# The per-head normalisation of an attention stage: reciprocal square root as Ln and Exp, the gating product moved from GpSimd to VectorE, and the heads' order shifted by one

### Which function is being tuned?

```python
xn = _layernorm(x)                                   # x: 8 x 2048 x 2048
# attention, 16 heads of 128
q = relu(xn @ Wq) / sqrt(128); k = relu(xn @ Wk) / sqrt(128)
v = xn @ Wv;                   u = silu(xn @ Wu)
kv  = einsum('bhlk,bhlv->bhkv', k, v)
out = einsum('bhlk,bhkv->bhlv', q, kv)
out = out / maximum(norm(out / sqrt(128)), 1e-12) * u   # per token and head
s = out @ Wo
# feed-forward, 16 blocks of 512, the 4 best blocks of each token
g = silu(ffn(xn))
x = x + s * g
```

### What does the change do?

The root and reciprocal, Sqrt on ScalarE and a reciprocal on VectorE, become Ln and Exp with scale -0.5, both on ScalarE. The product with u is formed on VectorE in `attn_mms`, right after the copy from PSUM, and written to `osb`; the broadcast factor is then multiplied into `osb` in place, also on VectorE. GpSimd no longer computes in the head loop. `ssbc(h - 2)` is called after `attn_mms(h - 1)` instead of before `stage_qu(h)`, and the last `attn_mms` before the last two `ssbc`. Before the first load of the output stage, GpSimd waits for the end of the head loop on the three other engines.

```diff
@@ stage_qu
             if ng == 0 and h >= 2:
-                p.w("scalar", cG, o_done[h - 2])
+                p.w("scalar", cV, au_done[h - 2])
@@ attn_mms
             p.e("vector", lambda e, ng=ng, sl=sl, par=par: e.tensor_copy(attnsb[par][:, ng * 512:(ng + 1) * 512], ap_[sl][:]), inc=cV)
             attn_evac[ng] = p.v(cV)
+            p.e("vector", lambda e, h=h, ng=ng, par=par: e.tensor_tensor(out=osb[:, h * L + ng * 512: h * L + (ng + 1) * 512], in0=attnsb[par][:, ng * 512:(ng + 1) * 512], in1=utsb[par][:, ng * 512:(ng + 1) * 512], op=OP.mult), inc=cV)
+        au_done[h] = p.v(cV)
@@ ssbc
             p.w("scalar", cV, ts_done)
-            p.e("scalar", lambda e, ng=ng: e.activation(out=srow2[0:1, 0:512], in_=srow[0:1, 0:512], func=AF.Sqrt), inc=cS)
-            sq2 = p.v(cS)
-            p.w("vector", cS, sq2)
-            p.e("vector", lambda e, ng=ng: e.reciprocal(out=srow[0:1, 0:512], in_=srow2[0:1, 0:512]), inc=cV)
-            rec_done = p.v(cV)
-            p.w("tensor", cV, rec_done)
+            p.e("scalar", lambda e: e.activation(out=srow2[0:1, 0:512], in_=srow[0:1, 0:512], func=AF.Ln), inc=cS)
+            p.e("scalar", lambda e: e.activation(out=srow[0:1, 0:512], in_=srow2[0:1, 0:512], func=AF.Exp, scale=-0.5), inc=cS)
+            rec_done = p.v(cS)
+            p.w("tensor", cS, rec_done)
...
-            p.e("vector", lambda e, ng=ng, sl=sl, par=par: e.tensor_tensor(out=tmp512[:], in0=attnsb[par][:, ng * 512:(ng + 1) * 512], in1=bcp[sl][:], op=OP.mult), inc=cV)
+            p.e("vector", lambda e, h=h, ng=ng, sl=sl: e.tensor_tensor(out=osb[:, h * L + ng * 512: h * L + (ng + 1) * 512], in0=osb[:, h * L + ng * 512: h * L + (ng + 1) * 512], in1=bcp[sl][:], op=OP.mult), inc=cV)
             omul1[ng] = p.v(cV)
-            p.w("gpsimd", cV, omul1[ng])
-            p.e("gpsimd", lambda e, h=h, ng=ng, par=par: e.tensor_tensor(out=osb[:, h * L + ng * 512: h * L + (ng + 1) * 512], in0=tmp512[:], in1=utsb[par][:, ng * 512:(ng + 1) * 512], op=OP.mult), inc=cG)
-            p.w("vector", cG, p.v(cG))
-        o_done[h] = p.v(cG)
+        o_done[h] = p.v(cV)
@@ the loop over heads
     for h in range(NH):
-        if h >= 2:
-            ssbc(h - 2)
         stage_qu(h)
         if h >= 1:
             attn_mms(h - 1)
+        if h >= 2:
+            ssbc(h - 2)
+    attn_mms(NH - 1)
     ssbc(NH - 2)
-    attn_mms(NH - 1)
     ssbc(NH - 1)
@@ before the output stage
+    p.w("gpsimd", cV, p2_end_V)
+    p.w("gpsimd", cS, p2_end_S)
+    p.w("gpsimd", cT, p2_end_T)
```

More of the change, by code:

```diff
@@ L503, in build @@
     o_done = {}
+    au_done = {}
     qu_done = {}
@@ L553, in attn_mms @@
         p.w("tensor", cS, qu_done[h])
+        au_done[h] = None
         for ng in range(4):
@@ L609, in build @@
             attn_mms(h - 1)
+        if h >= 2:
+            ssbc(h - 2)
+    attn_mms(NH - 1)
     ssbc(NH - 2)
-    attn_mms(NH - 1)
     ssbc(NH - 1)
-    o_all = p.v(cG)
+    p2_end_V = p.v(cV)
+    p2_end_S = p.v(cS)
+    p2_end_T = p.v(cT)
     p2.close()
```

### Where does the old version spend its time?

The page is one execution under the profiler, slowest core; times in us unless marked ns, Lnnn a source line. Parts: engine busy times, 40 slices in busy tenths (PEclk is TensorE's granted clock), DMA queues, the critical chain, the costliest instruction groups (busy, mean ns, idle before and its releaser), DMA issues.

```text
span 6975.4 us, 48930 instructions; the slowest of 8 cores (6862.4 to 6975.4 us)
## 1 busy us (share of the span) xinstructions
PE 3781.2 (54%) x15250; PEld 1526.8 (22%) x15250; DVE 1147.1 (16%) x1750; ACT 1345.1 (19%) x1923; POOL 481.4 (7%) x747
## 2 busy tenths in 40 slices
PE   2223767766666667566666766654443444434444
PEld 1111333322222222222222222221111111111111
DVE  3332000011111111111101111102213223131000
ACT  2222111122222222222222222221111111110000
POOL 0000000000000000000000000000000000002222
PEclk9999889988888888788878777765665665656776
DMA  1001111122233222323222222220000000002333
GB/s 38 31 31 55 49 49 43 52 87 79 85 91 96 80 76 83 112 85 97 92 83 79 82 76 79 85 72 24 12 24 21 16 24 12 24 12 82 104 101 100
DMA packets 154604, 439.64 MB, mean 63 GB/s; under 512 B 23232, under 2 KB 23232, under 8 KB 150256
## 3 DMA queue, kind: packets, MB, share of 16 engines
q1 hardware_dynamic: 101376, 251.70, 11.9%
q0 software_dynamic: 50928, 184.75, 8.8%
q10 hardware_dynamic: 2048, 0.07, 0.0%
HBM read 402.82 MB, written 33.55 MB: 63 GB/s over the span
## 4 chain that ended last, share of the span: by engine, by line
PE 42%; DMA 25%; ACT 12%; DVE 9%; issue 9%; POOL 2%; ACTq 1%; DVEq 0%; POOLq 0%; SPq 0%
PE hps L424 15%; DMA w2ring<-w2t 13%; PE yps L457 7%; PE qp L532 4%; DMA gst<-gscr 4%; PE qp L541 4%; PE kp L323 3%; DVE srow L589 3%; PE vp L328 3%; ACT w2b L447 2%; ACT w1b L415 2%; ACT hm L428 2%; PE bcp L594 2%; DMA woring<-wo 2%; DMA wring<-wur 2%
## 5 line engine op out<-in xcount | busy, mean ns | idle before, releaser
L457 PE MATMUL yps<-w2b,hm 128*128 128x512 bf16 x4096 | 983.5, 407 | 719.5 <-ACT w2b L447 719.5
L424 PE MATMUL hps<-A,w1b 128*128 128x512 bf16 x4096 | 1072.9, 428 | 317.3 <-ACT w1b L415 317.3
L457 PEld LDWEIGHTS yps<-w2b,hm 128*128 128x128 bf16 x4096 | 420.9, 103 | 1282.0 <-issue 907.9
L424 PEld LDWEIGHTS hps<-A,w1b 128*128 128x128 bf16 x4096 | 431.7, 107 | 958.8 <-issue 650.7
L532 PE MATMUL qp<-A,wqb 128*128 128x512 bf16 x1024 | 287.8, 455 | 374.9 <-ACT wub L519 374.9
L652 PE MATMUL sps<-wob,osb 128*128 128x512 bf16 x1024 | 303.4, 465 | 344.7 <-ACT wob L638 204.6
L447 ACT CAST w2b<-w2ring 128x512 bf16<-128x512 f32 x512 | 316.2, 617 | 865.2 <-DMA w2ring<-w2t 859.2
L466 DVE TENSOR_TENSOR y_acc<-y_acc,yps 128x1024 f32<-128x1024 f32 x224 | 273.6, 1221 | 1210.5 <-PE yps L457 1210.5
L443 POOL DMA_DIRECT2D w2ring<-w2t x256 | 137.3, 536 | 3808.0 <-ACT w2b L447 3793.6
L594 PE MATMUL bcp<-srow,onesrfs 1*128 1x512 f32 x128 | 130.6, 1121 | 405.2 <-DVE srow L589 405.2
L432 DVE TENSOR_TENSOR hm<-hm,mbc 128x1024 bf16<-128x1024 bf16 x128 | 88.6, 692 | 1471.7 <-ACT hm L428 1471.7
(11 more groups left out here) (92 smaller groups left out, 2339.4 us busy)
## 6 DMA issues: line engine op xcount, KB each, us to landing
w1ring<-w1r SPq DMA_DIRECT2D x256, 512.0 KB, 4.8
w2ring<-w2t SPq DMA_DIRECT2D x256, 256.0 KB, 3.4
w2ring<-w2t POOLq DMA_DIRECT2D x256, 256.0 KB, 3.4
xtile<-x POOLq DMA_DIRECT2D x16, 1024.0 KB, 5.2
wring<-wk SPq DMA_DIRECT2D x64, 256.0 KB, 3.8
wring<-wv SPq DMA_DIRECT2D x64, 256.0 KB, 3.8
gscr<-y_acc POOLq DMA_DIRECT2D x16, 1024.0 KB, 8.1
wring<-wqr POOLq DMA_DIRECT2D x64, 256.0 KB, 3.4
```

Source lines behind the costliest of these rows:

```text
L424: p.e("tensor", lambda e, i=i, ii=ii, ng=ng, sl=sl, hf=hf, tok0=tok0: e.matmul(hps[sl][:, ng * 512:(ng + 1) * 512], w1b[hf][:, ii * 128:(i ...
L457: p.e("tensor", lambda e, t8=t8, jc=jc, fg=fg, fh=fh, sl=sl: e.matmul(yps[sl][:, fg * 512:(fg + 1) * 512], hm[:, jc * 1024 + t8 * 128: jc ...
```

### How fast was the old version?

| what | before |
|---|---|
| device time, median of 2 runs | 6999.84 us (6901.65 to 7098.04) |
| the profiled execution: its device time | 6977.63 us |
| the profiled execution: span of the slowest core | 6975.4 us |
| spans of all 8 cores | 6862.4 to 6975.4 us |
| busy: TensorE matmul, weight load | 3781.2 us (54%), 1526.8 us (22%) |
| busy: VectorE, ScalarE, GpSimd | 1147.1 us (16%), 1345.1 us (19%), 481.4 us (7%) |
| 5300 to 5700 us (head loop): TensorE matmul busy | 179.82 of 400 us |
| 5300 to 5700 us: VectorE, ScalarE, GpSimd busy | 100.60, 63.51, 29.64 us |
| 5300 to 5700 us: granted TensorE clock | 0.64 |

### Faster or slower?

Run time went down by 4.8%.

The kernel after takes 6605.3 us (median of 11 runs, 6566.66 to 6756.35), the kernel before 7031.83 us (median of 10 runs, 6884.03 to 7098.04). The ratio is 0.9524 with a 95% interval of 0.9483 to 0.9565; the medians also hold runs in which one die (four of the eight cores) had a lower granted clock, and the ratio leaves those out. In the profiled execution of before, the median matmul of the u projections took 435 ns on core 3, the slowest core, and 379 ns on core 7; in that of after it took 379 ns on all eight cores.

What follows compares the result with a forecast made beforehand. One serial chain per head was taken to bind the head loop. Saving 18.9 us a head, fourteen heads give 265 us and two tail heads some 27, together 290, for 6690 us, range 6590 to 6850.

Steps and rivals of the forecast that it cites:

- Ln and Exp: Normalisation blocks: replacing Sqrt and reciprocal cuts 4.40 us to some 1.65, saving about 2.7 us a block, 10.8 a head.
- the chain of one head: Head loop: projections, attention product, four normalisation blocks, weight loads and next head run serially; TensorE waits out each block.
- strongest way to a slower kernel: Head loop: extra table loads plus projections at the lower granted clock for good, about 300 us more, near 7130; slower 0.02.
- The table: ScalarE in the blocks: both functions assumed to share one table; if not, 113 more loads cost 145 us, time 6830.
- GpSimd's product: Between a head's blocks: without it three transitions save 0.9 to 1.35 us each, together 3.4 us a head.
- The handover to the next head: Last block to next head's first cast: two tiles loaded early let the cast follow Exp, 7.9 us new saving a head.
- The products on VectorE: Ahead of a head's blocks: four products move to VectorE at about 0.8 us each, costing 3.2 us a head.
- The sum: Per head in the loop: 10.8 + 3.4 + 7.9 - 3.2 = 18.9 us saved.
- two at the end: Tail heads, beside fourteen heads in the loop that save 265 us: some 27 us, together 290.

### Why was the prediction right, and where its terms differ?

The kernel became faster, 0.9524 of the time before (0.9483 to 0.9565), 6605.3 us where 6690 with a range of 6590 to 6850 was forecast. The main cause is that one serial chain per head in the head loop became about 20 us shorter. From the first projection matmul of head 0 to the first load of the output stage, called the stage below, core 7 took 1657.1 us before and 1344.8 after: 312.3 us less, where 290 were forecast. The hit is a narrow one: 6605.3 lies 15 us above the range's lower end, and four of the eleven runs of after lay below it. The saving was 22 us larger than forecast, and it was taken from a time that holds some 57 us of a lower clock on one core; both push the forecast above the measured time. Two parts bring the saving about. Ln and Exp put alone into the kernel before took the stage to 1470.6 us, 186.5 less. Moving the product with u from GpSimd to VectorE, with GpSimd free to issue the loads and the heads still in the old order, took it from there to 1338.1 us, another 132.5. Shifting the order of the heads, tested by putting the old order back, is worth nothing that can be measured: 1338.1 us in the old order against 1344.8 in the new, within the spread of the cores (1336.3 to 1352.8 over both kernels).

**What binds.** The prediction said that the chain of one head is paid in full, with TensorE idle in it. That held. TensorE's wait for the last weight cast ahead of the projections was 383.1 us in 16 heads on core 7 before and 270.7 after, and its wait ahead of the matmuls that broadcast one over the root, for the reciprocal before and for Exp after, fell from 405.2 to 181.7 us. The groups of instructions of core 7 in the head loop show it, with busy us and mean ns ahead of the last bar and the idle time and its releaser behind it. Before:

```profile
L532 PE MATMUL qp<-A,wqb 128*128 128x512 bf16 x1024 | 259.9, 421 | 383.1 <-ACT wub L519 383.1
...
L594 PE MATMUL bcp<-srow,onesrfs 1*128 1x512 f32 x128 | 130.5, 1120 | 405.2 <-DVE srow L589 405.2
```

And after:

```profile
L533 PE MATMUL qp<-A,wqb 128*128 128x512 bf16 x1024 | 261.6, 423 | 270.7 <-ACT wub L520 270.7
...
L596 PE MATMUL bcp<-srow,onesrfs 1*128 1x512 f32 x128 | 130.6, 1121 | 181.7 <-ACT srow L591 181.7
```

The two waits fell by 112.4 and 223.5 us. The waits ahead of the sums (183.4 to 196.9 us) and of the attention product (21.5 to 32.0 us) grew by 24.0 in net: VectorE now forms the products ahead of them, and GpSimd's no longer stands between the blocks. That leaves 311.9 of the 312.3 us. The projections themselves kept their time, 259.9 and 261.6 us, and so did all of TensorE's matmuls in the stage, 696.5 and 698.2 us busy, so the gain isn't one of the clock. The forecast's strongest way to a slower kernel, projections that stay at the lower granted clock, did not come about; its price of about 300 us came without a working, and no run shows it.

**Ln and Exp.** Forecast: 2.7 us per block. Measured on core 7 in a head's last block: from Sqrt to the broadcast matmul 4.38 us before, from Ln to it 1.60 after, 2.78 less. The stage with these two alone was 186.5 us shorter; 64 blocks of 2.78 are 178, and TensorE's wait ahead of the broadcasts fell by 178.6, from 405.2 to 226.6 us. Another 7.2 us came off its wait for the weight casts (383.1 to 375.9), which the forecast did not count.

**The table.** The forecast assumed that Ln and Exp share a table, and priced two tables at 145 us. The trace has 14 table loads of 1283 ns at Ln and none at Exp. The Trainium skill's page "ScalarE: Activation LUTs", section "Table sets: the hidden batching unit", states that ln followed by exp takes one load, because one set holds both; the trace agrees, 14 loads for 64 pairs.

**GpSimd's product.** Forecast: 3.4 us per head, since the product no longer holds the next block in the three transitions between blocks. From the first row of a head's first block to that of its fourth, core 7 took 35.31 us before and 22.82 after, 12.49 less; three times 2.78 belong to Ln and Exp, so 4.15 us to the product. The term was sized 0.7 us too small: from the broadcast matmul to the next VectorE row each transition became 1.34 or 1.43 us shorter, none as little as the 0.9 us that the forecast used as a lower bound.

**The handover to the next head.** Forecast: 7.9 us, beside the 2.7 of the last block's Ln and Exp. Measured from the last block's first row to the first cast: 13.27 us before and 2.26 after on core 7, 11.0 less, so 8.2 beside 2.78. With the loads of 13 heads held on GpSimd until VectorE had finished, and nothing else changed, the first cast came 9.50 us after that row and the stage lost 88.5 us, 6.8 in each of the 13: most of this term is the early loads.

**The products on VectorE.** Forecast: minus 3.2 us. From the first copy of the attention product to the first block's first row it is 8.32 us before and 11.51 after: minus 3.19. In the timeline of after the products stand in the chain, 0.8 us from one start to the next:

```profile
5373.45 0.69 DVE L563 COPY attnsb<-ap 128x512 f32<-128x512 f32 x1 [45.61 <-PE ap L560]
5374.25 0.69 DVE L565 TENSOR_TENSOR osb<-attnsb,utsb 128x512 bf16<-128x512 f32 x1
...
5375.04 0.69 DVE L563 COPY attnsb<-ap 128x512 f32<-128x512 f32 x1
```

**The sum.** 4 x 2.78 + 4.15 + 8.2 - 3.19 = 20.3 us a head against 18.9 forecast. From one head's first cast to the next it is 105.6 us before (5266.22 to 5371.79) and 85.3 after (5324.77 to 5410.06), a difference of 20.3. In the mean of all such stretches with blocks in them it is 105.2 us before, in 14 heads, and 85.0 after, in 13. The forecast counted 14 such heads and two at the end, 265 and some 27 us, the latter without a working. But in the new order the blocks of three heads stand at the end: 13 x 20.2 = 262 us belong to the heads between, and the other 50 of the 312.3 to the start of the stage and the three last heads. They were not taken apart further.

**What the forecast had wrong in its base.** It doesn't name the time that the 290 us are taken from; 6690 fits the profiled execution, 6977.63 us, whose slowest core was core 3 with a span of 6975.4 us. There the stage took 1714.2 us on core 3 (4597.1 to 6311.3) and 1657.1 on core 7. The u projections' median matmul was 435 ns on the one and 379 on the other, and the mean granted clock from 4650 to 6190 us was 0.62 and 0.65 of full speed. So the base carried some 57 us of a lower clock on core 3, which has nothing to do with the chain. The 400.6 us between the two profiled spans are these 57.1 and the 312.3, 33.4 us that core 3 of before came later to the stage than core 7 of after, less 2.2 behind the stage.

**What the forecast split wrongly.** It credited the last block's 2.7 us to Ln and Exp and the rest of the handover to the free GpSimd. That holds only in the order in which it was added up. With Sqrt and the reciprocal put back into the kernel after, the stage took 1470.5 us, 125.7 more and not 171 to 178: TensorE waited 179.5 us more ahead of the broadcasts, but 53.6 less for the next head's casts. Once the loads are early, these casts follow ScalarE's part of the last block and pass the reciprocal on VectorE by; the first starts 1.54 us after that block's first row, against 2.26 in the kernel after. Both parts remove the same piece of chain there, and whichever comes second gets nothing for that piece. Each part without the other, Ln and Exp alone or the products' move (with the new order) beside Sqrt and the reciprocal, took 186.5 or 186.6 us off the stage; the two together took 312.3, not 373.

### What carries over to other kernels?

Where a chain crosses engines for every small block, count the handovers and the chain from one group's first row to the next group's, not the busy shares: here VectorE was busy a quarter of the stage before (424.0 of 1657 us), and TensorE still stood idle for 405.2 us of it until a reciprocal was done. Keep an engine that issues the next group's loads free of work that ends the current chain; two tiles loaded early were worth 6.8 us in each of 13 heads. Give a term its credit by both tests, alone and undone: if the two differ (186.5 and 125.7 us here), another part of the change covers the same piece of the chain.

### What was not expected of the hardware?

A table load cost the chain only its own length here. From the start of a block's first row to Ln it is 2.10 us with a load (5299.69 to 5301.79) and 0.83 without (5322.51 to 5323.34): 1.27 us more, against the 1.28 us of the load itself.

```profile
5299.69 0.68 DVE L587 TENSOR_SCALAR srow<-ssp 1x512 f32<-1x512 f32 x1 [1.34 <-PE ssp L584]
5300.50 1.28 ACT L590 ACT_TABLE_LOAD   x1 [3.54 <-DVE srow L587]
5301.79 0.63 ACT L590 ACTIVATE srow<-srow 1x512 f32<-1x512 f32 x1
```

The Trainium skill's page "ScalarE: Activation LUTs", section "What ACT_TABLE_LOAD costs", adds a drain of about 1380 ns to the load at every switch of the table; this trace shows none on the chain. ScalarE had stood idle for 3.54 us when the load began; whether that is the reason was not tried.
